# First stage of a two-layer perceiver block: four context loads, a clock-keeping tile of ones, scores between transposes, and an earlier head mask

## The chip, the cores and the metric

The kernel runs on one core of a Trainium2 chip. The metric is the device time of one execution in microseconds (us); three runs of the kernel before gave 230.48, 230.82 and 231.06 us. The engines are called PE (TensorE), PEld (its weight loads), DVE (VectorE), ACT (ScalarE), POOL (GpSimd) and SP (SyncE, which here issues nearly all DMAs).

## The reference

The input x is 2 batches of 128 rows by 128, the context is 2 batches of 2048 rows by 128, all float32. Six residual steps follow one another:

```
x = x + softmax(LN(x) @ ctx^T) @ ctx                       # A: cross attention, one head, 2048 keys
x = x + attn(LN(x), 16 heads of 8)                         # B
x = x + mx_quantised_linear(LN(x))                         # C
x = x + cross attention, 16 heads, softmax over the QUERY axis, keys and values from ctx   # D
x = x + linear attention with cumulative sums, 64 features a head                          # E
x = x + shared expert + top-8 of 32 experts                # F
```

The change concerns step A and one constant that step B uses.

## The kernel before

Each engine runs one list of instructions in the order written; semaphores order them across engines. Nothing is planned at run time: whatever stands first on an engine's list and waits holds all that is behind it.

Step A, as written for each batch b:

- SP loads x (L329), batch 0 of the context in two loads of 8 of its 16 row groups each (L331, L332), batch 1 in one load (L333), then the quantised weight wf and all other parameters. Each load has its own semaphore; PE waits for it.
- POOL builds the 128x128 identity `ident` (L417, L418; `consts_pool_ready` becomes 1), computes the two reciprocal deviations of the layer norm (L424), builds the head mask `mask16` (L434 to L438; `consts_pool_ready` becomes 2), and then a long list of other constants (L439 to L472), the last of which, `onesm`, makes `consts_pool_ready` 3.
- PE first multiplies `ident` with itself seven times (`keep_clock`, L1041), with no use for the result. Then `turn_context(b, i)` (L1048) transposes four 128x128 tiles of context into PSUM bank 4b+i; the bank is copied to `cxT` in SBUF, by ACT for even i (L573) and by DVE for odd i (L805). The normalised x is transposed too (`norm_T`, L1015) and copied by ACT to `xnT` (L542). A score product (L1067) then writes bank 4b+i again with the 128x512 scores. One float32 product is two MATMUL rows in the profile, one transpose is one row.
- In batch 0 all four groups of transposes come first and then all four score products; batch 1 follows in the same way.
- DVE takes the maximum of each bank of scores (L809) and the negated maximum of the four (L811). ACT exponentiates the 2048 scores in one instruction (`a_exp`, L577).
- PE transposes the probabilities (`turn_probs`, L1074), ACT and DVE copy them to `probsT` (L582 even chunks, L817 odd chunks), and `attend` (L1081) multiplies them with the context. The order on PE is turn_probs(0), attend(0, chunks 0 and 1), turn_probs(1), attend(0, chunks 2 and 3), attend(1, all four).
- On DVE, between the last negated maximum and the first copy of L817, stands the reduction of `mask16` to `mask4` (L813). It waits for `consts_pool_ready` 3. `mask4` itself is read only in step B (L610, L613, L839) and later.

After that DVE quantises wf (L770 to L783, placed here because it has time), divides and adds the result of step A (L825), and step B begins with transposes of the weights (L1093, L1097, L1101), keys products (L1018) and so on. `arena` is one large SBUF buffer; its first 4096 columns hold the probabilities `probs` from the first `a_exp` on.

Of the kernel before, what the change touches and what calls it, by code (L numbers as in the profile page):

```python
# [10 lines left out]
AX = mybir.AxisListType  # L11

B = 2
# [42 lines left out]
def perceiver(nc, a, out):  # L56
    with ExitStack() as ctx:
        def sb(name, shape, dt=F32):
            return ctx.enter_context(nc.sbuf_tensor(name, shape, dt))

        def sem(name):
            return ctx.enter_context(nc.semaphore(name))

        PS = ctx.enter_context(nc.psum_tensor("PS", [128, 8, 512], F32))
# [3 lines left out]
        ident = sb("ident", [128, 128])  # L68
# [13 lines left out]
        x = sb("x", [T, B, D])  # L82
        cx = sb("cx", [128, B, NT, D])
        vrow = sb("vrow", [VROWS, 128])
        vcol = sb("vcol", [128, VROWS])
        w0 = sb("w0", [128, 3, D])
        w0o = sb("w0o", [128, D])
        wf = sb("wf", [128, D])
        w1 = sb("w1", [128, 3, D])
# [5 lines left out]
        proj = sb("proj", [D, M])  # L95
# [6 lines left out]
        rowb = sb("rowb", [128, 8, D])  # L102
# [5 lines left out]
        cxT = sb("cxT", [D, B, NT, 128])  # L108
# [4 lines left out]
        xnT = sb("xnT", [D, B, T])  # L113
# [5 lines left out]
        arena = sb("arena", [128, 2 * B * S])  # L119
# [5 lines left out]
        mpart = sb("mpart", [T, B, 4])  # L125
# [63 lines left out]
        ld = {}  # L189

        def load_sem(name):
            ld[name] = sem("ld_" + name)
            return ld[name]

        for n in ["x", "cx0", "cx0b", "cx1", "vec", "w0", "wf", "w1", "wx", "rowb", "proj", "moe", "moe2"]:
            load_sem(n)
        vrow_zeroed = sem("vrow_zeroed")

# [2 lines left out]
        consts_pool_ready = sem("consts_pool_ready")  # L201
        consts_dve_ready = sem("consts_dve_ready")
# [4 lines left out]
        xnT_ready = sem("xnT_ready")  # L207
# [7 lines left out]
        ctxT_psum_ready = sem("ctxT_psum_ready")  # L215
        ctxT_act_ready = sem("ctxT_act_ready")
        ctxT_dve_ready = sem("ctxT_dve_ready")
        a_scores_ready = sem("a_scores_ready")
# [108 lines left out]
        def _(sp):  # L327
            xin, cin = a["x"], a["ctx_1024"]
            sp.dma_start(x[:, :, :], xin.rearrange("b t d -> t b d")).then_inc(ld["x"], 16)  # L329
            cxd = cin.rearrange("b (p j) d -> b p j d", j=NT)  # L330
            sp.dma_start(cx[:, 0, 0:8, :], cxd[0, :, 0:8, :]).then_inc(ld["cx0"], 16)  # L331
            sp.dma_start(cx[:, 0, 8:16, :], cxd[0, :, 8:16, :]).then_inc(ld["cx0b"], 16)  # L332
            sp.dma_start(cx[:, 1, :, :], cxd[1]).then_inc(ld["cx1"], 16)  # L333
            sp.dma_start(wf[:, :], a["L0_ffn_weight"]).then_inc(ld["wf"], 16)
            sp.wait_ge(vrow_zeroed, 1)
# [41 lines left out]
            for n in range(TILES // 2):  # L377
# [10 lines left out]
                if n in SPREAD_PAIRS:  # L388
                    j = SPREAD_PAIRS.index(n)
# [148 lines left out]
        def _(act):  # L538
            def xnT_copy(k):
                for b in range(B):  # L540
                    act.wait_ge(xnT_psum_ready, B * k + b + 1)
                    nc.scalar.copy(xnT[:, b, :], PS[:, XNT_BANKS[k][b], 0:T]).then_inc(xnT_ready, 1)  # L542
# [22 lines left out]
                nc.scalar.copy(wT[:, first:first + count, :],  # L565
                               PS[:, bank, 0:128 * count].rearrange("p (n o) -> p n o", n=count)).then_inc(wT_ready, count)

            for b in range(B):
                for i in (0, 2):
                    if b == 0 and i == 2:  # L570
                        xnT_copy(0)
                    act.wait_ge(ctxT_psum_ready, 4 * b + i + 1)
                    nc.scalar.copy(cxT[:, b, 4 * i:4 * i + 4, :],  # L573
                                   PS[:, 4 * b + i, :].rearrange("p (j s) -> p j s", j=4)).then_inc(ctxT_act_ready, 1)
            def a_exp(b):
                act.wait_ge(a_max_ready, b + 1)
                nc.scalar.activation(probs[:, b, :], PS[:, 4 * b:4 * b + 4, :].rearrange("p a s -> p (a s)"), ACT.Exp,  # L577
                                     bias=nmax[:, b:b + 1], accum_out=esum[:, b:b + 1]).then_inc(a_exp_ready, 1)
# [26 lines left out]
            nc.scalar.activation(q0T[:, :, :], PS[:, 0, 0:B * T].rearrange("p (b t) -> p b t", b=B), ACT.Identity,  # L605
                                 bias=vcol[:, V_Q0:V_Q0 + 1]).then_inc(b_q_ready, 1)
            act.wait_ge(b_k_ready, 1)
            act.wait_ge(consts_dve_ready, 1)
            for j in (2, 3):
                nc.scalar.activation(keys4[:, :, j, :], k0T[:, :, :], ACT.Copy, scale=mask4[:, j:j + 1]).then_inc(b_keys_act_ready, 1)  # L610
            act.wait_ge(b_q_ready, 1)
# [28 lines left out]
            for k in range(2, 5):  # L640
                v_copy(k)
            xnT_copy(2)
            act.wait_ge(consts_dve_ready, 2)

            def queries_high(g):
                act.wait_ge(d_q_psum_ready, g + 1)
# [89 lines left out]
        def _(dve):  # L736
            linked = [0]

            def link(ins):
                linked[0] += 1  # L740
                ins.then_inc(dve_step, 1)
                dve.wait_ge(dve_step, linked[0])

            v = nc.vector
# [12 lines left out]
            def normalise(k, b):  # L757
                dve.wait_ge(ln_rstd_ready, B * k + b + 1)
                return v.tensor_scalar(xn[:, b, :], x[:, b, :], mv[:, b, 0:1], rstd[:, b, 0:1], ALU.subtract, ALU.mult)

            def layer_norm(k):
                for b in range(B):
                    normalise(k, b).then_inc(xn_ready, 1)
# [28 lines left out]
            def add_residual(bank, k, b):  # L792
# [2 lines left out]
                dve.wait_ge(x_bias_ready, k)  # L795
                v.tensor_tensor(x[:, b, :], PS[:, bank, 0:D], xb[:, b, :], ALU.add).then_inc(x_ready, 1)

            dve.wait_ge(ld["x"], 16)
            for b in range(B):
                variance(b)  # L800
            layer_norm(0)
            for b in range(B):
                for i in (1, 3):
                    dve.wait_ge(ctxT_psum_ready, 4 * b + i + 1)
                    v.tensor_copy(cxT[:, b, 4 * i:4 * i + 4, :],  # L805
                                  PS[:, 4 * b + i, :].rearrange("p (j s) -> p j s", j=4)).then_inc(ctxT_dve_ready, 1)
                for i in range(4):
                    dve.wait_ge(a_scores_ready, 4 * b + i + 1)
                    last = v.tensor_reduce(mpart[:, b, i:i + 1], PS[:, 4 * b + i, :], AX.X, ALU.max)  # L809
                link(last)  # L810
                v.tensor_reduce(nmax[:, b:b + 1], mpart[:, b, :], AX.X, ALU.max, negate=True).then_inc(a_max_ready, 1)  # L811
            dve.wait_ge(consts_pool_ready, 3)
            v.tensor_reduce(mask4[:, :], mask16[:, :].rearrange("p (g c) -> p c g", g=G), AX.X, ALU.add).then_inc(consts_dve_ready, 1)  # L813
            for b in range(B):
                for i in (1, 3):
# [49 lines left out]
            for b in range(B):  # L865
                last = normalise(2, b)
# [89 lines left out]
            for b in range(B):  # L956
                dve.wait_ge(e_norm_safe, b + 1)
                last = v.reciprocal(qt[2 + b][:, 0:T], qt[b][:, 0:T])
# [10 lines left out]
            for b in range(B):  # L969
                last = v.max(top[:, b, :], aff[:, b, :])  # L970
# [38 lines left out]
        def _(pe):  # L1009
            mm = nc.tensor.matmul  # L1010

            def norm_T(k, batches=range(B)):
                for b in batches:
                    pe.wait_ge(xn_ready, B * k + b + 1)
                    nc.tensor.transpose(PS[:, XNT_BANKS[k][b], 0:T], xn[:, b, :], ident[:, :]).then_inc(xnT_psum_ready, 1)  # L1015
# [18 lines left out]
                if 1 in halves:  # L1034
                    last.then_inc(kv_psum_ready, 1)

            def keep_clock(moving, count):


                for _ in range(count):  # L1040
                    mm(PS[:, 5, 0:moving.shape[-1]], ident[:, :], moving, start=True, stop=True)  # L1041

            pe.wait_ge(consts_pool_ready, 1)
            keep_clock(ident[:, :], 7)

            def turn_context(b, i):
                for j in range(4):
                    last = nc.tensor.transpose(PS[:, 4 * b + i, 128 * j:128 * j + 128], cx[:, b, 4 * i + j, :], ident[:, :])  # L1048
                last.then_inc(ctxT_psum_ready, 1)

            pe.wait_ge(ld["cx0"], 16)
            turn_context(0, 0)
            turn_context(0, 1)
            norm_T(0)
            pe.wait_ge(ld["cx0b"], 16)
            turn_context(0, 2)
            turn_context(0, 3)
            for b in range(B):
                if b == 1:
                    pe.wait_ge(ld["cx1"], 16)  # L1060
                    for i in range(4):
                        turn_context(b, i)
                else:
                    pe.wait_ge(xnT_ready, 2)
                for i in range(4):
                    pe.wait_ge(ctxT_dve_ready if i % 2 else ctxT_act_ready, 2 * b + i // 2 + 1)
                    mm(PS[:, 4 * b + i, :], xnT[:, b, :], cxT[:, b, 4 * i:4 * i + 4, :].rearrange("p j s -> p (j s)"),  # L1067
                       start=True, stop=True).then_inc(a_scores_ready, 1)
            def turn_probs(b):
                pe.wait_ge(a_exp_ready, b + 1)  # L1070
                for i in range(4):
# [42 lines left out]
            for b in range(B):  # L1114
                last = mm(PS[:, 7, D * b:D * b + D], xnT[:, b, :], wT[:, 2, :], start=True, stop=True)
# [105 lines left out]
            for b in range(B):  # L1221
                last = nc.tensor.transpose(PS[:, 7, T * b:T * b + T], xn[:, b, :], ident[:, :])
# [92 lines left out]

            norm_T(3, (0,))
            keep_clock(wT[:, 0:4, :].rearrange("p n o -> p (n o)"), 2)
            norm_T(3, (1,))
            pe.wait_ge(xnT_ready, 8)
            for i in range(2):  # L1320
                mm(PS[:, i, 0:B * T], wT[:, 4 + i, :], xf, start=True, stop=True).then_inc(e_qk_psum_ready, 1)
            for b in range(B):
                last = mm(PS[:, 5, D * b:D * b + D], xnT[:, b, :], wT[:, 6, :], start=True, stop=True)
# [67 lines left out]
            for b in range(B):  # L1391
                last = mm(PS[:, 6, E * b:E * b + E], xnT[:, b, :], wr[:, :], start=False, stop=True, skip_group_check=True)
# [37 lines left out]
            for b in range(B):  # L1430
                last = nc.tensor.transpose(PS[0:2 * E, 7, T * b:T * b + T], wp[:, b, :, :].bitcast(F32).rearrange("p a e -> p (a e)"), ident[:, :])
# [43 lines left out]
```

## Time and profile before

| what | value |
|---|---|
| time, median of three runs | 230.82 us (230.48 to 231.06) |
| the profiled execution's own time | 227.96 us |
| its span | 226.1 us |
| PE busy | 211.4 us, 94% |
| DVE busy | 168.0 us, 74% |
| ACT busy | 152.2 us, 67% |
| POOL busy | 109.6 us, 48% |
| mean granted clock of PE | 0.992 of full |

The span is from the first to the last instruction of the profiled execution; its own time has 1.9 us around that. "Busy" is the time in which an engine has an instruction under way. PE's instructions overlap, so its busy time tells that it was occupied and not that it ran at its peak; where a stretch of equal instructions is to be priced, the distance between the starts is the measure. The granted clock is a share of 2.4 GHz. In the rows, "idle before <-" names what the engine was waiting for.

### The profile page before, as it was taken

The page shows a single profiled execution, that of the slowest core. Times are in us where ns is not written, and L with a number is a line of the kernel's source. Part 1 is how long each engine was busy: PE and PEld are TensorE (multiplying, and loading weights), DVE is VectorE, ACT ScalarE, POOL GpSimd, SP SyncE. Part 2 cuts the span into 40 slices and gives each one's busy share as a digit, 9 for nine tenths or more (in the row PEclk, how much of TensorE's full clock was granted, in tenths as well). Part 3 has the DMA queues.
Part 4 walks back from the last instruction along what each step waited for, and adds up shares of the span by engine and source line. Part 5 has one row for each costly group of instructions (what it writes and reads, how often), then busy time and mean ns, then how long its engine had stood idle before and what let it go on. Part 6 is the DMA issues. An engine that isn't in the chain of part 4 may idle for free.

```text
span 226.1 us, 5227 instructions
## 1 busy us (share of the span) xinstructions
PE 211.4 (94%) x1684; PEld 144.7 (64%) x1684; DVE 168.0 (74%) x388; ACT 152.2 (67%) x684; POOL 109.6 (48%) x168
## 2 busy tenths in 40 slices
PE   5799798999997889999999999999997899999995
PEld 5656794475786455555666655566644569679994
DVE  3275585847658989999999999999986366565664
ACT  2226318455757999999999999999991155243330
POOL 4789114601130478877777887777772250300000
PEclk9799999999999999999999999999999999999999
DMA  5845006962940134488698633330000000000000
GB/s 149 317 107 115 0 0 180 226 160 61 286 118 3 32 106 109 116 222 160 183 177 235 142 93 96 94 94 3 1 1 3 0 3 3 0 0 0 3 0 23
DMA packets 36056, 20.47 MB, mean 91 GB/s; under 512 B 4761, under 2 KB 35134, under 8 KB 35902
## 3 DMA queue, kind: packets, MB, share of 16 engines
q1 hardware_dynamic: 35886, 20.08, 34.5%
q8 instruction: 13, 0.21, 0.4%
q14 instruction: 13, 0.11, 0.2%
q10 hardware_dynamic: 144, 0.07, 0.1%
HBM read 15.55 MB, written 4.33 MB: 88 GB/s over the span
## 4 chain that ended last, share of the span: by engine, by line
POOL 37%; PE 36%; issue 11%; ACT 10%; DVE 3%; DMA 1%; POOLq 1%; DVEq 0%; ACTq 0%
POOL half L517 15%; POOL quart L524 8%; POOL vs L510 5%; ACT arena L683 4%; PE PS L1404 3%; PE PS L1405 3%; PE PS L1018 3%; PE PS L1081 3%; PE PS L1419 3%; PE PS L1180 3%; ACT arena L674 2%; POOL spread_r L467 2%; PE PS L1129 2%; PE PS L1342 2%; PE PS L1032 2%
## 5 line engine op out<-in xcount | busy, mean ns | idle before, releaser
L894 DVE TENSOR_REDUCE mD<-PS 128x4 fp32r<-128x512 f32 x128 | 82.8, 671 | 4.6 <-PE PS L1261 3.3
L683 ACT ACTIVATE arena<-PS 128x128 f32<-128x128 f32 x256 | 78.5, 466 | 0.0
L683 ACT ACTIVATION_READ_ACCUMULATOR arena<-PS 128x1 f32 x256 | 74.2, 400 | 0.0
L1261 PE MATMUL PS<-qst,kst 128*128 128x512 f32 x128 | 55.1, 433 | 2.4 <-DVE qst L878 1.2
L517 POOL TENSOR_TENSOR half<-arena 128x512 f32<-128x512 f32 x31 | 39.7, 1281 | 26.7 <-ACT arena L674 26.7
L674 ACT ACTIVATE arena<-PS 128x512 f32<-128x512 f32 x64 | 49.3, 771 | 0.0
L1268 PE MATMUL PS<-mD,minus_r 128*128 128x512 f32 x128 | 43.6, 380 | 0.0
L1261 PEld LDWEIGHTS PS<-qst,kst 128*128 128x128 f32 x128 | 23.8, 186 | 24.9 <-ACT arena L683 8.6
L1280 PE MATMUL PS<-arena,vs 128*32 128x256 f32 x512 | 34.3, 385 | 0.8 <-POOL vs L510 0.8
L1268 PEld LDWEIGHTS PS<-mD,minus_r 128*128 128x128 f32 x128 | 24.0, 188 | 3.5 <-DVE mD L894 0.8
L424 POOL TENSOR_TENSOR rstd<-mv,mhalf 128x1 f32<-128x1 f32 x12 | 6.7, 559 | 39.7 <-DVE mv L749 39.6
L1280 PEld LDWEIGHTS PS<-arena,vs 128*32 128x32 f32 x512 | 13.4, 109 | 14.6 <-issue 7.3
L524 POOL TENSOR_TENSOR quart<-half 128x256 f32<-128x256 f32 x31 | 22.6, 729 | 0.1
L723 ACT ACTIVATE arena<-PS,vcol 128x256 f32<-128x256 f32 (+1 forms) x17 | 7.9, 472 | 14.0 <-PE PS L1405 14.0
L510 POOL TENSOR_TENSOR vs<-big,rz 128x128 f32<-128x128 f32 x32 | 13.0, 407 | 5.1 <-DVE rz L912 2.0
L987 DVE SCALAR_TENSOR_TENSOR arena<-PS,vcol,arena 128x256 f32<-128x256 f32 (+1 forms) x17 | 8.2, 483 | 8.2 <-ACT arena L723 8.2
L899 DVE TENSOR_REDUCE z<-quart 128x8 f32<-128x256 f32 x31 | 12.7, 410 | 0.7 <-POOL quart L524 0.7
L573 ACT COPY cxT<-PS 128x512 f32<-128x512 f32 x4 | 2.3, 586 | 11.7 <-PE PS L1048 11.7
L1404 PE MATMUL PS<-xnT,cxT 128*128 128x256 f32 x32 | 9.8, 387 | 0.0
L542 ACT COPY xnT<-PS 128x128 f32<-128x128 f32 x10 | 2.4, 269 | 10.9 <-PE PS L1015 10.9
L1419 PE MATMUL PS<-wd,arena 128*128 128x128 f32 x64 | 9.5, 276 | 0.1
L1405 PE MATMUL PS<-xnT,cxT 128*128 128x256 f32 x32 | 9.5, 379 | 0.0
(220 smaller groups left out, 354.5 us busy)
## 6 DMA issues: line engine op xcount, KB each, us to landing
kst<-kscr SPq DMA_DIRECT2D x64, 128.0 KB, 2.7
kscr<-khi SPq DMA_DIRECT2D x8, 256.0 KB, 3.5
kscr<-arena SPq DMA_DIRECT2D x8, 256.0 KB, 3.5
cx<-in_ctx_dram SPq DMA_DIRECT2D x2, 512.0 KB, 5.7
cx<-in_ctx_dram SPq DMA_DIRECT2D x1, 1024.0 KB, 8.7
wxq<-in_L_xattn_Wq_dram SPq DMA_DIRECT2D x4, 64.0 KB, 3.5
qst<-qsel SPq DMA_DIRECT2D x16, 16.0 KB
w<-in_L_attn_qkv_w_dram SPq DMA_DIRECT2D x1, 192.0 KB, 2.6
```

The lines of the kernel that those rows point to most:

```text
L510: nc.gpsimd.tensor_tensor(vs[:, t % TSLOTS, :, :].rearrange("p g (h d) -> p (g h) d", h=GH), vx[:, t // NT, t % NT, :].rearrange("p (h d) ...
L517: nc.gpsimd.tensor_tensor(half[:, t % 2, :, :, :], ex[:, t % TSLOTS, 0:G:2, :, 0:T // 2], ex[:, t % TSLOTS, 0:G:2, :, T // 2:T], ALU.add). ...
L524: nc.gpsimd.tensor_tensor(quart[:, t % TSLOTS, :, :, :], half[:, t % 2, :, :, 0:T // 4], half[:, t % 2, :, :, T // 4:T // 2], ALU.add).the ...
L674: nc.scalar.activation(ex[:, t % TSLOTS, k % G, :, :].rearrange("p h t -> p (h t)"), PS[:, k % SBANKS, :], ACT.Exp, scale=SCALE).then_inc( ...
L683: last = nc.scalar.activation(ex[:, t % TSLOTS, k % G, h, :], PS[:, k % SBANKS, T * h:T * h + T], ACT.Exp, scale=SCALE, accum_out=z[:, t % ...
L894: v.tensor_reduce(mD[:, k % MSLOTS, :], PS[:, k % SBANKS, :].rearrange("p (h t) -> p h t", h=GH), AX.X, ALU.max).then_inc(d_max_ready, 1)
L1261: mm(PS[:, k % SBANKS, :], kst[:, t // 2 % KPAIRS, G * (t % 2) + g, :], qst[:, t // NT, g, :, :].rearrange("p h t -> p (h t)"), start=True ...
L1268: mm(PS[:, k % SBANKS, :], minus_r[:, :], mD[:, k % MSLOTS, :, None].broadcast_to([128, GH, T]), start=False, stop=True, skip_group_check= ...
L1280: last = mm(PS[32 * g:32 * g + 32, 6 + t // NT, 2 * T * part:2 * T * part + 2 * T], vs[:, t % TSLOTS, g, :], ex[:, t % TSLOTS, g, 2 * part ...
L1404: mm(PS[0:rows, 2 * (n % 3), 0:B * T], lg_, xf, start=True, stop=True)
L1405: mm(PS[0:rows, 2 * (n % 3), B * T:2 * B * T], lu, xf, start=True, stop=True).then_inc(f_gate_up_ready, 1)
L1419: last = mm(PS[:, 6 + b, 0:D], hh[:, n % 3, T * b:T * b + T] if n else hh[0:I, 0, T * b:T * b + T], wd[:, n - 1, :] if n else wds[:, :], s ...
```

## The change

In step A:

1. SP: batch 0 of the context is loaded in four loads of four row groups each, with a semaphore for each, in place of two.
2. DVE: before anything else it sets the first 256 columns of `arena` to 1.0, and `consts_dve_ready` becomes 1 by that; the later waits on that semaphore go up by one.
3. PE: the opening run of useless products works on this tile of ones, ten times, and waits for it and not for `ident`; one more such product stands behind `norm_T(0)`.
4. PE, batch 0: the order is turn 0, turn 1, norm_T, one keeping product, turn 2, scores 0, scores 1, turn 3, scores 2, scores 3. Batch 1 stays four turns and four scores.
5. DVE, batch 0: copy 1, max 0, copy 3, max 1, max 2, max 3. ACT's order is the same as before.
6. DVE: `mask4` waits for `consts_pool_ready` 2 in place of 3.

```diff
+            for i in range(4):
+                sp.dma_start(cx[:, 0, 4 * i:4 * i + 4, :], cxd[0, :, 4 * i:4 * i + 4, :]).then_inc(ld[f"cx0_{i}"], 16)
-            sp.dma_start(cx[:, 0, 0:8, :], cxd[0, :, 0:8, :]).then_inc(ld["cx0"], 16)
-            sp.dma_start(cx[:, 0, 8:16, :], cxd[0, :, 8:16, :]).then_inc(ld["cx0b"], 16)
...
+            v.memset(arena[:, 0:256], 1.0).then_inc(consts_dve_ready, 1)
             dve.wait_ge(ld["x"], 16)
...
+            ctxT_copy(0, 1)
+            a_max(0, 0)
+            ctxT_copy(0, 3)
+            a_max(0, 1)
+            a_max(0, 2)
+            link(a_max(0, 3))
+            a_negmax(0)
+            ctxT_copy(1, 1)
+            ctxT_copy(1, 3)
+            for i in range(3):
+                a_max(1, i)
+            link(a_max(1, 3))
+            a_negmax(1)
-            dve.wait_ge(consts_pool_ready, 3)
+            dve.wait_ge(consts_pool_ready, 2)
             v.tensor_reduce(mask4[:, :], mask16[:, :].rearrange("p (g c) -> p c g", g=G), AX.X, ALU.add).then_inc(consts_dve_ready, 1)
...
-            def keep_clock(moving, count):
+            def keep_clock(moving, count, warm=ident[:, :]):
                 for _ in range(count):
-                    mm(PS[:, 5, 0:moving.shape[-1]], ident[:, :], moving, start=True, stop=True)
+                    mm(PS[:, 5, 0:moving.shape[-1]], warm, moving, start=True, stop=True)
+            pe.wait_ge(consts_dve_ready, 1)
+            keep_clock(arena[:, 128:256], 10, arena[:, 0:128])
             pe.wait_ge(consts_pool_ready, 1)
-            keep_clock(ident[:, :], 7)
...
+            pe.wait_ge(ld["cx0_0"], 16)
             turn_context(0, 0)
+            pe.wait_ge(ld["cx0_1"], 16)
             turn_context(0, 1)
             norm_T(0)
+            keep_clock(arena[:, 128:256], 1, arena[:, 0:128])
+            pe.wait_ge(ld["cx0_2"], 16)
             turn_context(0, 2)
+            pe.wait_ge(xnT_ready, 2)
+            a_scores(0, 0)
+            a_scores(0, 1)
+            pe.wait_ge(ld["cx0_3"], 16)
             turn_context(0, 3)
+            a_scores(0, 2)
+            a_scores(0, 3)
+            pe.wait_ge(ld["cx1"], 16)
+            for i in range(4):
+                turn_context(1, i)
+            for i in range(4):
+                a_scores(1, i)
```

## Rows read from the trace of the kernel before

**Rows 1.** The page: busy time (share, instructions), and the chain's shares.

```profile
PE 211.4 (94%) x1684; PEld 144.7 (64%) x1684; DVE 168.0 (74%) x388; ACT 152.2 (67%) x684; POOL 109.6 (48%) x168
...
POOL 37%; PE 36%; issue 11%; ACT 10%; DVE 3%; DMA 1%; POOLq 1%; DVEq 0%; ACTq 0%
```

**Rows 2.** Chain of waits, 14 to 37 us: start, duration, what.

```profile
22.85 0.22 POOL onesm L472
...
23.09 0.18 DVE mask L813
23.27 0.61 DVE arena L817
```

**Rows 3.** Timeline of PE, 0 to 36 us: start, duration, instruction, count, idle before.

```profile
1.87 3.30 PE L1041 MATMUL PS<-ident 128*128 128x128 f32 x14 [1.87 <-POOL ident L418]
6.29 1.09 PE L1048 MATMUL PS<-ident,cx 128*128 128x128 f32 x8 [1.12 <-DMA cx<-in_ctx_dram]
...
8.38 1.97 PE L1048 MATMUL PS<-ident,cx 128*128 128x128 f32 x8 [0.79 <-DMA cx<-in_ctx_dram]
10.14 4.42 PE L1067 MATMUL PS<-cxT,xnT 128*128 128x512 f32 x8
14.41 1.91 PE L1048 MATMUL PS<-ident,cx 128*128 128x128 f32 x16
16.15 3.60 PE L1067 MATMUL PS<-cxT,xnT 128*128 128x512 f32 x8
19.59 1.91 PE L1074 MATMUL PS<-ident,arena 128*128 128x128 f32 x16
21.34 1.06 PE L1081 MATMUL PS<-cx,arena 128*128 128x128 f32 x8
23.93 1.16 PE L1081 MATMUL PS<-cx,arena 128*128 128x128 f32 x8 [1.53 <-DVE arena L817]
24.92 1.91 PE L1074 MATMUL PS<-ident,arena 128*128 128x128 f32 x16
```

**Rows 4.** Granted clock by stretch: us, busy time of each engine, PEclk, DMA share.

```profile
7.00:8.00 1.00, 0.59 (x6) 0.36 (x4) 0.59 (x1) 0.96 (x3) 0.70 (x4) 1.00 1.01 410
...
9.00:10.00 1.00, 1.00 (x7) 1.00 (x6) 0.00 (x0) 0.47 (x1) 0.75 (x2) 0.50 0.51 179
```

**Rows 5.** Timeline of SP, 0 to 22 us, and landing times of the three context loads.

```profile
1.32 0.44 SPq L331 DMA_DIRECT2D cx<-in_ctx_dram  x1
1.81 0.43 SPq L332 DMA_DIRECT2D cx<-in_ctx_dram  x1
2.29 0.43 SPq L333 DMA_DIRECT2D cx<-in_ctx_dram  x1
...
4.09 1.59 SPq L337 DMA_DIRECT2D vrow<-in_L_ffn_bu_dram  x1
...
DMA to landing us min/median/max: 4.9/6.5/8.7
```

**Rows 6.** Timelines of ACT and POOL in the first 24 us.

```profile
7.52 0.43 ACT L542 COPY xnT<-PS 128x128 f32<-128x128 f32 x2
9.54 0.58 ACT L573 COPY cxT<-PS 128x512 f32<-128x512 f32 x1 [1.58 <-PE PS L1048]
20.71 1.97 ACT L577 ACTIVATE arena<-PS,nmax 128x2048 f32<-128x2048 f32 x1
...
1.09 0.20 POOL L417 MEMSET ident<- 128x128 f32 x1
...
5.44 0.20 POOL L437 TENSOR_SCALAR_AFFINE_SELECT mask<-mask 128x16 f32<-128x16 f32 x1
```

**Rows 7.** Timeline of DVE, 7 to 24 us.

```profile
10.39 0.69 DVE L805 COPY cxT<-PS 128x512 f32<-128x512 f32 x1 [2.29 <-PE PS L1048]
...
12.89 0.69 DVE L809 TENSOR_REDUCE mpart<-PS 128x1 f32<-128x512 f32 x1 [0.17 <-PE PS L1067]
...
20.52 0.16 DVE L811 TENSOR_REDUCE nmax<-mpart 128x1 f32<-128x4 f32 x1
```

More of the change, by code:

```diff
@@ L193, in load_sem @@
             return ld[name]
-        for n in ["x", "cx0", "cx0b", "cx1", "vec", "w0", "wf", "w1", "wx", "rowb", "proj", "moe", "moe2"]:
+        for n in ["x", "cx0_0", "cx0_1", "cx0_2", "cx0_3", "cx1", "vec", "w0", "wf", "w1", "wx", "rowb", "proj", "moe", "moe2"]:
             load_sem(n)
@@ L566, in w_copy, with ctxT_copy @@
                                PS[:, bank, 0:128 * count].rearrange("p (n o) -> p n o", n=count)).then_inc(wT_ready, count)
[L568 to L574, printed above, removed]
+            def ctxT_copy(b, i):
+                act.wait_ge(ctxT_psum_ready, 4 * b + i + 1)
+                nc.scalar.copy(cxT[:, b, 4 * i:4 * i + 4, :],
+                               PS[:, 4 * b + i, :].rearrange("p (j s) -> p j s", j=4)).then_inc(ctxT_act_ready, 1)
+            ctxT_copy(0, 0)
+            xnT_copy(0)
+            ctxT_copy(0, 2)
+            ctxT_copy(1, 0)
+            ctxT_copy(1, 2)
             def a_exp(b):
@@ L607, in _ @@
             act.wait_ge(b_k_ready, 1)
-            act.wait_ge(consts_dve_ready, 1)
+            act.wait_ge(consts_dve_ready, 2)
             for j in (2, 3):
@@ L642, in _ @@
             xnT_copy(2)
-            act.wait_ge(consts_dve_ready, 2)
+            act.wait_ge(consts_dve_ready, 3)
             def queries_high(g):
@@ L801, in _, with ctxT_copy, a_max, a_negmax @@
             layer_norm(0)
[L802 to L810, printed above, removed]
-                v.tensor_reduce(nmax[:, b:b + 1], mpart[:, b, :], AX.X, ALU.max, negate=True).then_inc(a_max_ready, 1)
-            dve.wait_ge(consts_pool_ready, 3)
+            def ctxT_copy(b, i):
+                dve.wait_ge(ctxT_psum_ready, 4 * b + i + 1)
+                v.tensor_copy(cxT[:, b, 4 * i:4 * i + 4, :],
+                              PS[:, 4 * b + i, :].rearrange("p (j s) -> p j s", j=4)).then_inc(ctxT_dve_ready, 1)
+            def a_max(b, i):
+                dve.wait_ge(a_scores_ready, 4 * b + i + 1)
+                return v.tensor_reduce(mpart[:, b, i:i + 1], PS[:, 4 * b + i, :], AX.X, ALU.max)
+            def a_negmax(b):
+                v.tensor_reduce(nmax[:, b:b + 1], mpart[:, b, :], AX.X, ALU.max, negate=True).then_inc(a_max_ready, 1)
+            ctxT_copy(0, 1)
[12 more added lines that the diff above has]
+            dve.wait_ge(consts_pool_ready, 2)
             v.tensor_reduce(mask4[:, :], mask16[:, :].rearrange("p (g c) -> p c g", g=G), AX.X, ALU.add).then_inc(consts_dve_ready, 1)
@@ L1049, in turn_context, with a_scores @@
                 last.then_inc(ctxT_psum_ready, 1)
-            pe.wait_ge(ld["cx0"], 16)
+            def a_scores(b, i):
+                pe.wait_ge(ctxT_dve_ready if i % 2 else ctxT_act_ready, 2 * b + i // 2 + 1)
+                mm(PS[:, 4 * b + i, :], xnT[:, b, :], cxT[:, b, 4 * i:4 * i + 4, :].rearrange("p j s -> p (j s)"),
+                   start=True, stop=True).then_inc(a_scores_ready, 1)
+            pe.wait_ge(ld["cx0_0"], 16)
             turn_context(0, 0)
+            pe.wait_ge(ld["cx0_1"], 16)
             turn_context(0, 1)
             norm_T(0)
-            pe.wait_ge(ld["cx0b"], 16)
+            keep_clock(arena[:, 128:256], 1, arena[:, 0:128])
+            pe.wait_ge(ld["cx0_2"], 16)
             turn_context(0, 2)
+            pe.wait_ge(xnT_ready, 2)
+            a_scores(0, 0)
+            a_scores(0, 1)
+            pe.wait_ge(ld["cx0_3"], 16)
             turn_context(0, 3)
[L1058 to L1068, printed above, removed]
+            a_scores(0, 2)
[5 more added lines that the diff above has]
+                a_scores(1, i)
             def turn_probs(b):
```

## The prediction

> **What bounds the kernel now.** I read the page first: PE is busy 94% of the span, yet the chain that ended last has POOL at 37% [rows 1]. That does not fit a kernel bound by PE throughout, so the next view is the chain of waits in the first 37 us. There the chain runs through POOL's list of constants up to `onesm` (22.85 + 0.22 us), from there into DVE's `mask4` at 23.09, the copy L817 at 23.27, and only then to PE [rows 2]. The reader is to see that a head mask which nothing needs before step B stands in front of a copy that PE needs now. The timeline of PE shows what that is worth: attend on chunk 0 starts at 21.34 and lasts 1.06, attend on chunk 1 starts at 23.93, and 1.53 us of idle stand before it [rows 3]. So from 6.29 us on PE is the engine to follow; its pauses before that row are 1.12 us (first context load), 0.79 us (second load) and this 1.53 us.
>
> The third view is the granted clock. It is 1.00 in the stretch from 7 to 8 us and 0.50, that is 1.2 in place of 2.4 GHz, from 9 to 10 us [rows 4]. Before it fell, PE had been idle for 1.12 us and again for 0.79 us. Eight transposes that start at 8.38 take until 10.14, 0.22 us each, where sixteen from 14.41 to 16.15 take 0.11 each [rows 3]. The four scores of batch 0 take 10.14 to 14.41, 4.27 us; those of batch 1 take 16.15 to 19.59, 3.44 us, 0.86 each [rows 3].
>
> **The change part by part.** Prices at full clock from rows: four transposes 0.44 (1.74 / 4), one score product 0.86, an ACT copy of a bank 0.58, both `xnT` copies 0.43, a DVE copy 0.69, a maximum 0.69, and 0.17 from the end on PE to the start on DVE [rows 3, 6, 7].
>
> Loads. The three context loads are issued at 1.32, 1.81 and 2.29 and land 4.9, 6.5 and 8.7 us later: at 6.2, 8.3 and 11.0 [rows 5]. The second 512 KB take 2.1 us after the first. Halved, my estimate is 5.2, 6.2, 7.3 and 8.3 for the quarters. Two more issues of about 0.45 push batch 1's load and everything behind it by some 0.9 us in SP's list. Batch 1's data lie behind batch 0's on the same engines until 8.3, so an issue at 3.3 in place of 2.3 should still be early, and I leave its landing at 11.0. Bounds: at best each quarter is 0.3 earlier; at worst the issue of this load stalls as that of the `vrow` load does at 4.09 (1.59 long, [rows 5]), and it lands at 12.6.
>
> Tile of ones. No row shows a DVE memset of 128x256; the nearest is POOL's of 128x128, 0.20 [rows 6], so 0.2 to 0.4. It lies beside the wait for x and costs DVE nothing; PE can start at 1.2 or so in place of 1.87. Seven keeping products, 14 rows, took 3.30 us [rows 3], some 0.43 to 0.47 each, so ten take 4.3 to 4.7 and end at 5.5 to 5.9. The first quarter may wait 0.5 us for that; the second does not, so it costs nothing. The `ident` wait is long over by then.
>
> Batch 0 on PE, one after another: turn 0 at 5.7 to 6.15, turn 1 at 6.3 (data 6.2) to 6.75, norm_T two transposes to 7.0, one keeping product to 7.25, turn 2 at 7.3 (data 7.3) to 7.75. ACT copies bank 0 from 6.35 to 6.95 and `xnT` from 7.2 to 7.65, so scores 0 start at 7.8 and end at 8.65, scores 1 at 9.5. Quarter 3 came at 8.3: turn 3 to 9.95. Scores 2 to 10.8. Scores 3 need DVE's copy of bank 3: DVE has max 0 from 8.8 to 9.5, then the copy from 10.1 to 10.8, so scores 3 run from 10.9 to 11.75. Batch 1 landed at 11.0. Its turns start at 11.75 in place of 14.41 [rows 3]: 2.7 us earlier. Of this some 0.9 + 0.8 = 1.7 is the clock (8 transposes 1.76 against 0.88, scores 4.27 against 3.44) and 1.0 the order: scores 0 and 1 no longer stand behind the last transposes.
>
> Does DVE or ACT take over? DVE from 10.8: max 1, 2, 3 to 12.9, negated maximum (0.16, [rows 7]) to 13.1, two copies of batch 1 to 14.5. PE's scores of batch 1 start at 11.75 + 1.74 = 13.5, need the first of these copies at 14.35 (it ends at 13.75) and end at 16.95. ACT copies banks 0 and 2 of batch 1 by 13.9 and exponentiates 13.9 to 16.0, before turn_probs(0) can start at 16.95 (19.59 before). Both have about 1 us to spare.
>
> Head mask. `mask16` is complete at 5.64 (5.44 + 0.20, [rows 6]), so the wait for the second constant is over when DVE comes to it. turn_probs(0) ends at 18.7, attend on chunk 0 at 19.75. DVE ends batch 1's maxima 0.16 after 17.8, computes the mask in 0.18 [rows 2] and copies chunk 1 by 18.8. PE's 1.53 us of idle go entirely. What is late next is `a_exp(1)`: it starts 0.03 after the negated maximum (20.52 + 0.16, ACT at 20.71 [rows 6, 7]) and lasts 1.97 and a read of 0.2, so it moves to 18.0 and ends by 20.2; attend on chunk 1 ends at 20.7. PE is the later of the two by 0.5 us, and turn_probs(1) starts at 20.7 in place of 24.92 [rows 3]. Alone, without a faster front, the mask would be worth the 1.53: `a_exp(1)` ended at 22.8, chunk 1 would have ended at 23.4.
>
> POOL's constants still end at 23.1; the next that needs POOL is the layer norm of step B, near 32.0 less the gain, 27.8, so the cover is over 4 us. Behind turn_probs(1) PE is busy without a pause to step B, and step B's loads are issued by 20 us. I see no fixed time later on; the rest moves as a whole.
>
> Sum: 2.7 + 1.5 = 4.2 us. From the profiled execution's 227.96: 223.8, span 221.9. The median of the runs is 2.86 above the profiled one; by the same distance the forecast is 230.82 - 4.2 = 226.6.
>
> **A rule that speaks against it.** In the profile the eight transposes from 6.29 on were followed by a fall of the clock, and the keeping product between the turns is one only [rows 3, 4]. The Trainium skill, "TensorE: Matmul & The Clock Gate", section "Part 4: PE-mode transpose", says that the full clock doesn't engage for transposes, since they don't count as busy in the same way; by it the front, still mostly transposes up to 7.75, could lose the clock as before. The trace neither proves nor refutes it: sixteen transposes at 14.41 ran at full clock, but right behind products.
>
> **The rivals.**
> (a) The clock falls in the front all the same. For it: the turns still wait for data near 6.2 and 7.3, and are as many. Against it: pauses of 0.15 and 0.05 where there were 1.12 and 0.79, and scores from 7.8 on. Price: with the half clock from 8.4 to 11.8, scores 0 and 1 end near 10.6, turn 3 at 11.5, scores 2 at 12.4, scores 3 at 13.3. The front gains 1.1, with the mask 2.6: 228.2.
> (b) The loads take the front's gain away. If batch 1 lands at 12.6, its turns start 0.85 later than planned: gain 3.35, 227.5. If the quarters also come no earlier in effect than the halves did, only the mask is left: 230.82 - 1.53 = 229.3.
> (c) Slower: the opening products fail to hold the clock, and PE runs at 1.2 GHz over most of step A. The place is PE's dense stretch up to turn_probs(1), the price is half the length of each stretch at the half clock (eight transposes 1.76 against 0.88 [rows 3]). It decides from 8.4 us more at the half clock than before, since 4.2 are to be eaten up; at 10 us more the time is 231.6. Against it: from 14.41 to 22.4 the same kinds of work kept to the distances of the full clock [rows 3].
> (d) More than planned: if quarters land early and the order is worth more, with scores 3 not waiting for DVE, 5 us: 225.8.
>
> **How the numbers follow.** Forecast, 226.6, own range 226.0 to 227.2: 0.60. (a) 0.15. (b) 0.12, its end at 229.3 a quarter of that. (c) 0.03. (d) 0.07. Something in which neither gain arrives, within 0.3% (0.7 us, which is what a measurement of this kernel can tell from no change): 0.03. The range from 225.6 to 228.6 holds the forecast, (d), (a) and most of (b). Faster by over 0.3% 0.94, within 0.3% 0.03, slower 0.03.
>
> **What would show it.** The row of L813 at some 18.1 with no wait on POOL, and none on DVE before the second attend; turns of batch 1 at 11.75; granted clock 1.00 from 8 to 12 us, and score products 0.86 apart; context quarters landing at 5.2, 6.2, 7.3, 8.3 and batch 1 at 11; turn_probs(1) at 20.7. Wrong it would be if batch 1's turns start after 13 us, if ACT's exponentials rather than PE end the wait before turn_probs(1), or if a later part of the kernel has grown by what the front has lost.

## The result

| | time, us | median | profiled execution | its span |
|---|---|---|---|---|
| before, 6 runs | 229.57 to 231.06 | 230.14 | 227.96 | 226.1 |
| after, 6 runs | 223.71 to 224.53 | 224.05 | 223.95 | 222.2 |

The ratio after to before is 0.9747, with a 95% interval of 0.9707 to 0.9786: 6.1 us in the medians came off where 4.2 were forecast, and 224.05 lies below the range of 225.6 to 228.6. The median of before over six runs is 0.68 us below the 230.82 that the forecast started from. Between the two profiled executions the difference is 4.01 us, and 3.9 in the spans. So the sum read from one profile came within 0.2 us of the other profile (223.8 forecast), and missed the median by 2.55 us.

The timeline of PE in the first 28 us of the kernel after (start, duration, instruction, count, idle before); it answers to [rows 3]:

```profile
1.25 4.06 PE L1061 MATMUL PS<-arena 128*128 128x128 f32 x20 [1.25 <-DVE arena L802]
6.02 1.25 PE L1069 MATMUL PS<-ident,cx 128*128 128x128 f32 x8 [0.71 <-DMA cx<-in_ctx_dram]
...
7.98 1.90 PE L1074 MATMUL PS<-cxT,xnT 128*128 128x512 f32 x4
9.72 0.60 PE L1069 MATMUL PS<-ident,cx 128*128 128x128 f32 x4
10.15 2.07 PE L1074 MATMUL PS<-cxT,xnT 128*128 128x512 f32 x4
12.06 1.91 PE L1069 MATMUL PS<-ident,cx 128*128 128x128 f32 x16
13.81 3.60 PE L1074 MATMUL PS<-cxT,xnT 128*128 128x512 f32 x8
17.25 1.91 PE L1102 MATMUL PS<-ident,arena 128*128 128x128 f32 x16
18.99 1.95 PE L1109 MATMUL PS<-cx,arena 128*128 128x128 f32 x16
20.78 1.91 PE L1102 MATMUL PS<-ident,arena 128*128 128x128 f32 x16
```

Behind the first context quarter the rows of step A list no pause on a DMA or on another engine: attend takes its two chunks in one piece (16 rows at 18.99), where [rows 3] had 1.53 us of idle between them. turn_probs(1) starts at 20.78, in place of 24.92.

DVE in the same stretch; these rows answer to [rows 2, 7]:

```profile
9.06 0.69 DVE L814 TENSOR_REDUCE mpart<-PS 128x1 f32<-128x512 f32 x1 [1.07 <-PE PS L1074]
10.35 0.69 DVE L809 COPY cxT<-PS 128x512 f32<-128x512 f32 x1 [0.60 <-PE PS L1069]
...
18.17 0.16 DVE L817 TENSOR_REDUCE nmax<-mpart 128x1 f32<-128x4 f32 x1
18.25 0.17 DVE L833 TENSOR_REDUCE mask<-mask 128x4 f32<-128x16 f32 x1
18.33 0.69 DVE L837 COPY arena<-PS 128x512 f32<-128x512 f32 x1
```

The mask (L833) follows the negated maximum with no wait, and the copy follows the mask. The page's chain no longer runs through the constants: POOL had 37% of it [rows 1], PE now leads, and what POOL still has is work of later steps.

```profile
PE 42%; POOL 30%; ACT 11%; issue 10%; DVE 3%; DMA 2%; POOLq 1%; SPq 0%; DVEq 0%; ACTq 0%
```

### The profile page after: what moved, and what is told of

Read it like the earlier page. It is cut to its first block, busy times and chain, and to the rows that moved or that the text cites. A ratio compares the mean times of both kernels' runs of the same rounds, so it can differ in the third digit from the quotient of the medians.

```text
span 222.2 us, 5247 instructions
## 1 busy us (share of the span) xinstructions
PE 210.8 (95%) x1692; PEld 144.3 (65%) x1692; DVE 168.1 (76%) x389; ACT 152.6 (69%) x684; POOL 109.8 (49%) x168
## 4 chain that ended last, share of the span: by engine, by line
PE 42%; POOL 30%; ACT 11%; issue 10%; DVE 3%; DMA 2%; POOLq 1%; SPq 0%; DVEq 0%; ACTq 0%
POOL half L517 16%; POOL quart L524 8%; POOL vs L510 5%; ACT arena L687 4%; PE PS L1432 4%; PE PS L1433 3%; PE PS L1109 3%; PE PS L1074 3%; PE PS L1038 3%; PE PS L1447 3%; PE PS L1208 3%; ACT arena L678 2%; DMA cx<-in_ctx_dram 2%; PE PS L1157 2%; PE PS L1370 2%
## 5 line engine op out<-in xcount | busy, mean ns | idle before, releaser
L678 ACT ACTIVATE arena<-PS 128x512 f32<-128x512 f32 x64 | 49.9, 779 | 0.0
L1289 PEld LDWEIGHTS PS<-qst,kst 128*128 128x128 f32 x128 | 23.8, 187 | 25.3 <-ACT arena L687 8.9
L484 POOL TENSOR_TENSOR vm<-v,onesm 128x128 f32<-128x128 f32 x16 | 6.7, 460 | 5.0 <-DVE v L861 2.9
```

Of the source, the lines that this page charges most:

```text
L678: nc.scalar.activation(ex[:, t % TSLOTS, k % G, :, :].rearrange("p h t -> p (h t)"), PS[:, k % SBANKS, :], ACT.Exp, scale=SCALE).then_inc( ...
L1289: mm(PS[:, k % SBANKS, :], kst[:, t // 2 % KPAIRS, G * (t % 2) + g, :], qst[:, t // NT, g, :, :].rearrange("p h t -> p (h t)"), start=True ...
```

## The experiments

The open question after the result was where the other 2 us came from. My theory for the first runs: the profiled execution of before was not a typical one, ordinary runs lose more to the half clock.

**1. The kernel before, again.** No edit.

> The kernel before, run again, to see every run's span and granted clock. Theory T1: its profiled execution (227.96 us, span 226.1, mean clock 0.992) was one with little time at the half clock, and its ordinary runs have more of it: a run of 230 us then has a span near 228.3 and a mean clock of about 0.975 to 0.985, and the time falls with the clock over the runs. Theory T2: the 2.2 us between the profiled execution and the median are outside the clock (loads that land later, or time around the span): clock 0.992 in runs of 230 us too, or a span of 226 in them.

Measured: 12 runs with a median of 229.54 us (229.55 for the 29 other runs of before on the chip). They are not spread evenly. Each run has its span and mean granted clock, and the 29 runs of before fall into three groups: 6 at 227.83 to 227.96 us (clock 0.999 or 1.000), 12 at 229.29 to 229.59 (0.992 or 0.993), 11 at 230.22 to 230.85 (0.985). The twelve of this run do much the same: 3, 5 and 4. The execution that was profiled here was one of the slowest group, with a span of 228.3 and a clock of 0.985. Its timeline of PE, the same columns:

```profile
7.33 1.09 PE L1048 MATMUL PS<-ident,cx 128*128 128x128 f32 x8
8.26 3.60 PE L1067 MATMUL PS<-cxT,xnT 128*128 128x512 f32 x8
11.70 1.91 PE L1048 MATMUL PS<-ident,cx 128*128 128x128 f32 x16
...
18.63 1.06 PE L1081 MATMUL PS<-cx,arena 128*128 128x128 f32 x8
23.83 2.07 PE L1081 MATMUL PS<-cx,arena 128*128 128x128 f32 x8 [4.14 <-DVE arena L817]
25.69 3.39 PE L1074 MATMUL PS<-ident,arena 128*128 128x128 f32 x16
28.92 5.52 PE L1081 MATMUL PS<-cx,arena 128*128 128x128 f32 x48
```

This is another kernel to look at than that of [rows 3], with the same instructions. The front kept its clock, the second half of the context landed 1 us earlier, and PE reached the first attend at 18.63 in place of 21.34. But the second attend starts at 23.83, as before at 23.93: the place is pinned by POOL's list of constants, whatever the front does, and the pause in front of it has grown from 1.53 to 4.14 us. DVE's row names what it waited for:

```profile
23.00 0.18 DVE L813 TENSOR_REDUCE mask<-mask 128x4 f32<-128x16 f32 x1 [5.03 <-POOL onesm L472]
```

The clock fell in the pause, and behind it PE runs at the half clock. The granted clock by stretch (us, busy time of PE, PEld, DVE, ACT, POOL, then PEclk, DMA share, GB/s):

```profile
20.00:22.00 2.00, 0.00 (x0) 0.00 (x0) 0.00 (x0) 0.54 (x2) 2.00 (x1) 0.97 0.12 24
22.00:24.00 2.00, 0.17 (x1) 0.17 (x2) 1.00 (x3) 0.00 (x0) 1.08 (x5) 0.50 0.00 0
24.00:26.00 2.00, 2.00 (x10) 2.00 (x11) 0.37 (x1) 0.00 (x0) 0.00 (x0) 0.50 0.00 0
26.00:28.00 2.00, 2.00 (x11) 2.00 (x10) 0.35 (x1) 0.58 (x1) 0.00 (x0) 0.50 0.00 0
28.00:30.00 2.00, 2.00 (x17) 2.00 (x16) 1.21 (x3) 0.58 (x1) 0.00 (x0) 0.82 0.00 0
```

The attend of one chunk takes 1.86 us (23.83 to 25.69) in place of 0.99, the sixteen transposes 3.23 in place of 1.75: 2.35 us lost, and the span is 2.2 longer. T1 holds for the slow groups (span 228.3, clock 0.985).

It doesn't hold that the time simply falls with the mean clock. One of the twelve runs took 227.88 us with a clock of 0.992, as the profiled execution of before took 227.96 with 0.992, while runs at 229.5 have the same 0.992 or 0.993. So as much half clock cost 1.6 us at the end in some runs and nothing in others. In the trace of before it lay ahead of the pinned attend [rows 4]; in the traces with a clock of 0.985 or 0.993 (this one and those of experiments 3 and 4) it lies behind it.

**2. The head mask alone.**

```diff
-            dve.wait_ge(consts_pool_ready, 3)
+            dve.wait_ge(consts_pool_ready, 2)
             v.tensor_reduce(mask4[:, :], ...
```

> The kernel before with the head mask waiting for the second constant, nothing else of the change. T1 (a PE pause of 1.53 us goes, as in the trace of before): 1.5 us faster than before, 228.6. T2 (the pause is longer in ordinary runs, or the wait counts for more with the second exponential): 2 us or more faster, 228.1 or less. Rival, the pause holds nothing back: equal to before.

Measured: 225.32 us (223.51 to 225.79, 6 runs), ratio 0.9802 (0.9757 to 0.9848): 4.2 us of the change's 6 from one digit, as T2 had it (2 us or more) and far from T1's 1.5. The profiled execution of this kernel took 225.79, only 2.2 us less than that of before; most of the rest of the 4.2 is the half clock behind the pause, which is gone in all six runs (clock 1.000). Without the pin the time of the front reaches the end: two of the six runs are at 223.5 and 223.6, four at 225.3 to 225.8. The profiled one is of the latter:

```profile
5.96 1.97 PE L1048 MATMUL PS<-ident,cx 128*128 128x128 f32 x8 [0.73 <-DMA cx<-in_ctx_dram]
7.71 0.64 PE L1015 MATMUL PS<-ident,xn 128*128 128x128 f32 x2
8.14 1.91 PE L1048 MATMUL PS<-ident,cx 128*128 128x128 f32 x8
9.85 4.36 PE L1067 MATMUL PS<-cxT,xnT 128*128 128x512 f32 x8
14.05 1.91 PE L1048 MATMUL PS<-ident,cx 128*128 128x128 f32 x16
```

Eight transposes take 1.75 us up to the next row, 0.22 each, the distance of the half clock, and four scores 4.2 us where 3.44 is the full clock: some 2.3 us later at 14.05 than 11.70 in experiment 1. So the front can itself run slowly, which before hid in the pause; that the four runs at 225.3 to 225.8 all had this front and the two at 223.5 and 223.6 a fast one is my reading of the two groups, as only one was profiled. The granted clock (the third number from the right) doesn't show it:

```profile
6.00:8.00 2.00, 2.00 (x10) 2.00 (x11) 0.04 (x1) 0.58 (x1) 1.55 (x7) 1.00 1.03 434
8.00:10.00 2.00, 2.00 (x11) 2.00 (x10) 0.65 (x1) 1.06 (x3) 1.52 (x4) 1.00 0.98 323
```

The two fastest runs of the mask alone are as fast as any of the kernel after (223.71 at best). The whole change has a ratio of 0.9747 and the mask alone 0.9802, 1.3 us apart with intervals that overlap; so what the rest of the change brings, if anything, is that runs of the slower group become rare.

**3. Everything but the head mask.** The kernel after with `consts_pool_ready` 3 at `mask4`.

> The kernel after with the head mask waiting for the third constant again: only loads, tile of ones and order are changed. POOL's constants end at 23.1 as before, so DVE's copy and PE's second attend stay where they were, and the faster front only lengthens the pause. T1 (the pause takes it all, apart from later losses of the clock): equal to before's profiled execution, and in the median faster only by what the clock lost in ordinary runs of before cost behind 23.9 us, so 0 to 1 us faster. Rival, the parts add (front 2.7 us by itself): 227.4.

Measured: 229.99 us (229.39 to 230.78, 12 runs), ratio 1.0023 (0.9993 to 1.0053). The whole rework of the front, by itself, brings nothing, neither the 0 to 1 us of T1 nor the 2.7 of the rival, and the runs suggest why: none of the twelve is in the 227.9 group, six are at 229.4 to 229.6 (clock 0.993), six at 230.4 to 230.8 (0.985). A front that is early makes the pause long (3.82 us in the profiled execution), and by their mean clocks all twelve lost clock as that one did. The rows around the second attend, and the granted clock there (third number from the right):

```profile
18.98 1.06 PE L1109 MATMUL PS<-cx,arena 128*128 128x128 f32 x8
23.86 2.08 PE L1109 MATMUL PS<-cx,arena 128*128 128x128 f32 x8 [3.82 <-DVE arena L837]
25.72 2.66 PE L1102 MATMUL PS<-ident,arena 128*128 128x128 f32 x16
```

```profile
24.00:26.00 2.00, 2.00 (x10) 2.00 (x11) 0.40 (x1) 0.00 (x0) 0.00 (x0) 0.50 0.00 0
26.00:28.00 2.00, 2.00 (x14) 2.00 (x13) 0.45 (x1) 0.60 (x2) 0.00 (x0) 0.69 0.00 0
```

**4. The tile of ones alone.** The kernel before with the memset, ten products on ones, and one behind norm_T; two loads, old order, old mask.

> The kernel before with the tile of ones, ten opening products and one behind norm_T; two loads, old order, old mask. The front is faster if the clock holds, but POOL's constants still hold the second attend at 23.9. T1: clock 1.00 from 8.4 to 11.8 us, turns of batch 1 near 12.9 in place of 14.41, time 0 to 1 us below before. Rival (two pauses for data make the clock fall all the same): clock as before, time as before.

Measured: 229.55 us (227.95 to 230.88, 12 runs), ratio 1.0005 (0.9973 to 1.0037). Eleven of the twelve runs have a mean clock of 0.993 or 0.985, one has 0.999 (227.95 us). In the profiled one batch 1's turns start at 11.93, earlier than 14.41 as T1 had it, and the second attend at 23.99 with 4.08 us of idle. The early turns can't be put down to the ones: experiment 1 had 11.70 without them. The time is that of the kernel before.

**5. The pause filled.** The kernel of experiment 4, with work for PE in the pause.

```diff
             turn_probs(0)
+            pe.wait_ge(a_probsT_act_ready, 1)
+            for _ in range(17):
+                mm(PS[:, 0, 256:384], ident[:, :], ident[:, :], start=True, stop=True)
             attend(0, (0, 1))
```

> Separates the pause from the clock that it costs: the kernel with the tile of ones alone (head mask still waits for the third constant, 229.5 us), with 17 useless 128x128 products between turn_probs(0) and the first attend, where PE would stand idle for 4 us. They take 17 x 0.215 = 3.7 us and end near 22.5, before the 23.9 at which POOL's constants let the second attend start. T1 (the runs of 229.5 and 230.6 are those in which the clock fell in the pause; the pin itself costs the same in all): every run at 227.9 us, clock 0.999 to 1.000; 1.6 us faster than ones_only. Rival (something else made them longer): times spread from 227.9 to 230.8 as before, or all slower by what the products take.

Measured: 228.12 us (228.02 to 228.37, 12 runs), ratio 0.9928 (0.9897 to 0.9959), clock 0.999 or 1.000 in all twelve. The runs of before beside it show their three groups again (4, 7 and 6 of 17). PE:

```profile
19.05 3.96 PE L1092 MATMUL PS<-ident 128*128 128x128 f32 x34
22.85 1.06 PE L1084 MATMUL PS<-cx,arena 128*128 128x128 f32 x8
24.06 1.16 PE L1084 MATMUL PS<-cx,arena 128*128 128x128 f32 x8 [0.15 <-DVE arena L818]
25.06 1.91 PE L1077 MATMUL PS<-ident,arena 128*128 128x128 f32 x16
```

and its clock:

```profile
22.00:24.00 2.00, 1.91 (x18) 1.72 (x16) 0.77 (x3) 0.00 (x0) 1.31 (x5) 1.00 0.00 0
24.00:26.00 2.00, 1.94 (x17) 1.94 (x18) 0.60 (x2) 0.31 (x1) 0.00 (x0) 1.00 0.00 0
```

Seventeen products with no use for their result make the kernel 1.7 us faster in the median than the kernel before beside it, whose time experiment 4 had without them (ratio 1.0005), though the second attend still starts at 24.06. That tells the two costs of the old wait apart. The pin itself, with the clock kept, is 228.1. The clock lost around the pause is another 1.6 or 2.7 us (the distances of the groups of experiment 1), in 23 of those 29 runs.

**6 to 9. What the parts of the front are worth once the mask is early.** The kernel after, mask_ones, two_loads and old_order ran together on one chip, old_keep together with experiment 5. The edits: *mask_ones* is experiment 4 plus experiment 2; *two_loads* is the kernel after with

```diff
-            for i in range(4):
-                sp.dma_start(cx[:, 0, 4 * i:4 * i + 4, :], cxd[0, :, 4 * i:4 * i + 4, :]).then_inc(ld[f"cx0_{i}"], 16)
+            for i in (0, 2):
+                sp.dma_start(cx[:, 0, 4 * i:4 * i + 8, :], cxd[0, :, 4 * i:4 * i + 8, :]).then_inc(ld[f"cx0_{i}"], 16)
```

*old_order* is the kernel after with all four turns of batch 0 ahead of its scores on PE, and both copies ahead of the maxima on DVE; *old_keep* is the kernel after with

```diff
-            pe.wait_ge(consts_dve_ready, 1)
-            keep_clock(arena[:, 128:256], 10, arena[:, 0:128])
             pe.wait_ge(consts_pool_ready, 1)
+            keep_clock(ident[:, :], 7)
...
-            keep_clock(arena[:, 128:256], 1, arena[:, 0:128])
```

The kernel after:

> The kernel after, again, beside the three variants. T1 (the head mask's wait pinned PE at 23.9 us and the long pause cost clock; with it gone the front counts): 224.0 us, granted clock 0.999 to 1.000 in every run, no run above 225.

mask_ones:

> The kernel before with the early head mask and the tile of ones (ten products, one behind norm_T); two loads, old order of turns and scores. T1: in the second profile of the kernel before, with the full clock in the front, batch 1's turns began at 11.70, against 12.06 in the kernel after. So loads and order bring nothing once the clock holds: 223.6, as the two fastest runs of the mask alone, equal to after or 0.3 us faster. Rival (the order is worth the 1.0 us of my prediction): 225.0.

two_loads:

> The kernel after with batch 0's context in two loads instead of four (turn 0 and 1 wait for the first, 2 and 3 for the second), new order kept. T1: equal to after within 0.4 us (the first half landed at 6.0 in the second profile of before, as the second quarter here). Rival (quarters let PE start sooner): 0.5 to 1 us slower, 224.8.

old_order:

> The kernel after with batch 0's turns all ahead of the scores, on PE and DVE, four loads and the ones kept. T1 (the order brings nothing, it costs 0.2 to 0.4 us since PE waits for DVE's copy of bank 3, which stands behind a maximum): 223.7. Rival (my prediction's 1.0 us for the order): 225.0.

old_keep:

> The kernel after with the old opening run (seven products on the identity) and no product behind norm_T; four loads, new order, early mask. T1 (the tile of ones is there for the runs in which the clock fell in the front, as the mask alone showed with four of six runs at 225.3 to 225.8): some runs at 223.7 to 224.0, some 1 to 2 us above, median 224.3 to 225.0. Rival (quarters and order leave no pause in which the clock could fall): as after, all runs 223.7 to 224.5.

| kernel | median | runs, from to | ratio to before (95%) | batch 1's turns start |
|---|---|---|---|---|
| after | 223.87 | 4, 223.80 to 224.47 | 0.9738 (0.9699 to 0.9778) | 12.15 |
| mask_ones | 224.31 | 6, 223.57 to 226.02 | 0.9759 (0.9719 to 0.9798) | 12.44 |
| two_loads | 224.12 | 4, 223.95 to 224.20 | 0.9743 (0.9704 to 0.9781) | 12.54 |
| old_order | 224.39 | 6, 223.82 to 224.81 | 0.9750 (0.9713 to 0.9787) | 12.76 |
| old_keep | 223.84 | 6, 223.61 to 225.43 | 0.9757 (0.9708 to 0.9805) | 12.26 |

All five lie within 0.55 us of one another, and their intervals overlap almost wholly. The kernel after and two_loads came as T1 had them. Beside the kernel after, the old order is 0.5 us slower and the two loads 0.25, neither clear of noise with four or six runs. The 1.0 us that I gave the order is not seen, but T1's guess that it brings nothing (223.7 for old_order, 223.6 for mask_ones) was not met either: the measured 224.39 and 224.31 lie between T1 and the rival's 225.0. With the old order the turns started 0.6 later (old_order) or 0.3 later (mask_ones) in the profiled executions, and the profile of experiment 1, old in everything, has them at 11.70, ahead of all. What differs is when the loads land. In old_order's profile PE waited for the last quarter:

```profile
7.11 0.60 PE L1069 MATMUL PS<-ident,cx 128*128 128x128 f32 x4
8.84 0.66 PE L1069 MATMUL PS<-ident,cx 128*128 128x128 f32 x4 [1.13 <-DMA cx<-in_ctx_dram]
9.33 3.60 PE L1074 MATMUL PS<-cxT,xnT 128*128 128x512 f32 x8
```

The new order puts scores 0 and 1 in that gap; that is its use, in a run whose last quarter is late. What the tile of ones is worth stays open. The first eight transposes took 0.11 to 0.14 us each in the traces of after, mask_ones, two_loads and old_order, which have it, and 0.22 in that of old_keep (5.35 to 7.11), which has not; yet old_keep's median is that of after, as its rival expected (T1 had 224.3 to 225.0), and in its trace the first two scores already took 0.91 us each (8.09 to 9.91), near the 0.86 of the full clock. Single slow runs came both without the ones (old_keep, 225.43, one of six) and with them (mask_ones, 226.02, one of six); the ten runs of the kernel after show none above 224.53. These are too few runs to say which part prevents them.

## Why the prediction was wrong

**What held.** The reading of the chain: a mask that nothing needs yet, behind POOL's list, held the second attend. The mask at 18.25 (forecast 18.1) had no wait; turn_probs(1) at 20.78 (20.7), so that PE and not the exponential is the later one (ACT's ended near 20.4); batch 1's turns at 12.06 (11.75); batch 1's load at 11.0 (3.24 + 7.8; forecast 11.0). Span 222.2 against 221.9. Rival (a) did not come: PE's pauses in the front shrank to one of 0.71, the scores ran 0.86 apart (13.81 to 17.25), and no run of after is near 228.2. The Trainium skill's rule on transposes ("TensorE: Matmul & The Clock Gate", section "Part 4: PE-mode transpose"), by which the front could have lost the clock, had no effect here to be seen: with batch 0's sixteen context transposes between 6.02 and 10.15, among a few products, the granted clock stayed at 1.00 and the scores behind them ran at the distances of the full clock.

**The step that failed: "by the same distance the forecast is 230.82 - 4.2".** I took the 2.86 us between the profiled execution of before and the median as something that the change would leave alone. It was not: in the kernel after the same distance is 0.10 us (224.05 less 223.95). Of the 2.86, 0.68 came from a base of three runs that were slower than the six together; the rest is in the main a loss that the change removes. The profiled execution was, by its time, of the fastest group (6 of 29): its front was slowed by its own clock, its pause was a short 1.53, and no loss of clock followed. The runs that make the median are at 229.5 or 230.6. The one of them that was profiled (experiment 1), and those of experiments 3 and 4 with the same times and clocks, show the opposite: front early, pause near 4 us, half clock around its end or behind it. How often the front of before was late is not shown: experiment 2 would have it late in four runs of six, while before had only 6 of 29 in the fastest group; and a run at 227.9 with a clock of 1.000 can also be one with an early front whose clock held, as all twelve of experiment 5. The change removes the pause and with it that loss. Worked with what the runs show: the pin removed with the clock kept, 228.1 to some 224.0, is 4.1; the clock behind the pause, the median 229.85 less 228.12 beside experiment 5, is 1.7; together 5.8, against 6.1 in the result and 6.0 in experiment 6.

**Two terms missed against each other.** From trace to trace the front gained 2.35 us (batch 1's turns from 14.41 to 12.06) where 2.7 were forecast: the first quarter landed near 6.0 in place of 5.2, and PE's first turn came at 6.02 in place of 5.7. The mask's term was 1.8 in place of 1.53: from the first attend to turn_probs(1) it was 3.58 us before and 1.79 after, as the row's idle time counts less than the distance between the starts. That the sum of 4.2 met the 4.14 at turn_probs(1) is in part luck.

**The front's 1.7 for the clock was booked in the wrong place.** In the execution that was profiled, the front did lose the clock from 8.4 to 11.8, and the term was right for it. But as a gain of the median it is none: while the mask waits, a faster front is worth zero or less (experiment 3, ratio 1.0023; experiment 4, 1.0005), as POOL pins the second attend at 23.8 to 24.1 in every trace with the old wait. I had put the two terms, 2.7 for the front and 1.53 for the pause, side by side as though each were there by itself; they are one sum, from 24.9 to 20.7, of which the pause takes what the front has not. Mask alone: forecast 1.53, measured 4.2.

**The term of 1.0 for the order was mis-sized.** Its measured worth is 0 to 0.5 us (experiments 6 to 9). My reading, argued from the landing times and not tested, is that the old order's cost was in the late load and the slow clock of that one execution.

**The range.** A sign was in front of me: two kinds of number for one kernel, 227.96 and 230.48 to 231.06, 1.1% apart, where the runs lay within 0.25% of each other. That gap was larger than anything else in the sum but the front, and had no row to explain it. It should have been a rival of its own ("what the profile doesn't show goes too"), with 230.82 - 4.2 - 2.9 = 223.7 as its end, next to the 223.8 forecast for the profiled execution.

## What to carry over

When the time of the profiled execution lies outside the runs' own spread, the profile shows another course of the kernel than the median has: ask which term of the sum depends on it, and take a second profile before the forecast. A wait that is pinned by another engine's list, as here by POOL's, swallows every gain ahead of it, so look for the pin first, and count gains ahead of it only together with its removal. A pause of PE costs its length and can cost the clock behind it; here the second part was 2.35 us in one trace, for a pause of 4.14.

## What the runs showed of the hardware

- The same kernel on the same chip ran in three groups, at 227.9, 229.5 and 230.6 us, with mean granted clocks of 0.999 to 1.000 (in two runs 0.992), 0.992 to 0.993 and 0.985. In three traces a pause of 3.8 to 4.1 us went with a fall to the half clock, in the pause (experiment 1), at its end (experiment 3) or shortly behind it (experiment 4), and the run of experiment 1 had about twice as much of it (mean clock 0.985 against 0.993); a pause of 1.53 us in [rows 3] had no such fall. What decides between the groups from run to run stays open.
- PE started at half its speed, and the granted clock in the rows doesn't show it. The fourteen product rows from 1.87 took 3.30 us [rows 3], about 0.23 each; the 34 such rows of experiment 5 from 19.05 took 3.80, 0.11 each; the column reads 1.00 for both. In the trace of experiment 2 it reads 1.00 in the whole front, while eight transposes from 5.96 took 0.22 us each, twice the 0.11 of those at 14.05. That this is the half clock is inferred from the factor of two; in these first microseconds the distance between the starts of equal instructions tells more than the column.
- The context quarters landed 4.6 to 5.6 us after their issues in the kernel after and 4.2 to 6.0 in old_order, and the halves of the same data 4.9 and 6.5 in one execution of before, 4.7 and 5.5 in another. So one 512 KB load differed by 1 us between executions of one kernel, as much as I had given to the order.
